# A two-layer graph kernel: the stacks of queries and keys with one copy less, staged in their own space

**Trace summary.** The page is one execution under the profiler, slowest core; times in us unless marked ns, Lnnn a source line. Parts: engine busy times, 40 slices in busy tenths (PEclk is TensorE's granted clock), DMA queues, the critical chain, the costliest instruction groups (busy, mean ns, idle before and its releaser), DMA issues.

```text
span 5124.4 us, 119656 instructions
## 1 busy us (share of the span) xinstructions
PE 4668.1 (91%) x43020; PEld 4039.5 (79%) x43020; DVE 3152.7 (62%) x5794; ACT 2907.0 (57%) x5415; POOL 1219.8 (24%) x1383
## 2 busy tenths in 40 slices
PE   3899989999799997999979999799997998979998
PEld 2788878888688786887868878688786887868877
DVE  2564856548565594645946459464694646946478
ACT  2553856439464494644946449364593635936368
POOL 1022420224102241023410234103341034310343
PEclk9999999999999998999989999899998999989999
DMA  8322242231412315023150231502315024151241
GB/s 288 72 114 65 58 97 53 110 85 39 113 38 109 93 38 121 26 106 93 40 123 22 106 93 41 122 22 105 101 34 125 18 105 101 38 122 42 82 108 54
DMA packets 136563, 425.52 MB, mean 83 GB/s; under 512 B 25856, under 2 KB 49024, under 8 KB 132352
## 3 DMA queue, kind: packets, MB, share of 16 engines
q1 hardware_dynamic: 113200, 353.38, 22.9%
q0 software_dynamic: 22736, 64.00, 5.6%
HBM read 236.01 MB, written 30.28 MB: 52 GB/s over the span
## 4 chain that ended last, share of the span: by engine, by line
issue 45%; PE 30%; POOL 8%; SPq 7%; DMA 6%; DVE 2%; ACT 1%; POOLq 0%; DVEq 0%; ACTq 0%
PE ps L1041 13%; SPq L361 7%; PE ps L1057 7%; PE ps L1027 6%; DMA arena<-stg 3%; POOL stat L431 2%; DMA A<-in_adj 1%; POOL O L673 1%; POOL X L669 1%; POOL O L657 1%; PE ps L957 1%; POOL stat L429 1%; PE ps L958 1%; PE ps L959 1%; DVE stg L470 1%
## 5 line engine op out<-in xcount | busy, mean ns | idle before, releaser
L900 DVE CUSTOM_DVE_ANT_0 T<-ps,A 128x1024 f32<-128x1024 f32 x1184 | 1438.9, 1216 | 154.5 <-PE ps L1029 106.1
L768 ACT ACTIVATE T<-T,nmax 128x1024 f32<-128x1024 f32 x1280 | 1475.6, 1157 | 78.7 <-DVE nmax L900 78.5
L1041 PE MATMUL ps<-ident,T 128*128 128x128 f32 x10240 | 1381.2, 279 | 1.7 <-ACT T L768 1.5
L1041 PEld LDWEIGHTS ps<-ident,T 128*128 128x128 f32 x10240 | 1174.0, 142 | 249.7 <-ACT T L768 101.1
L1027 PE MATMUL ps<-arena 96*128 96x512 f32 x2560 | 1027.3, 451 | 165.6 <-DMA arena<-stg 122.8
L912 DVE COPY PT<-ps 128x512 f32<-128x512 f32 x1088 | 747.6, 687 | 493.5 <-PE ps L1041 487.7
L799 ACT COPY PT<-ps 128x512 f32<-128x512 f32 x1280 | 753.8, 589 | 366.2 <-PE ps L1041 349.4
L1057 PEld LDWEIGHTS ps<-PT,V 128*48 128x48 f32 (+1 forms) x20480 | 768.7, 116 | 116.7 <-issue 106.3
L1057 PE MATMUL ps<-PT,V 128*48 128x128 f32 (+1 forms) x20480 | 853.6, 275 | 4.9 <-DVE O L932 4.9
L1027 PEld LDWEIGHTS ps<-arena 96*128 96x128 f32 x2560 | 443.1, 197 | 220.6 <-issue 155.8
L745 ACT ACTIVATE stg<-ps,small 128x512 fp32r<-128x512 f32 x176 | 115.0, 686 | 677.3 <-DMA arena<-stg 483.9
(11 more groups left out here) (97 smaller groups left out, 6684.5 us busy)
## 6 DMA issues: line engine op xcount, KB each, us to landing
arena<-split_ff SPq DMA_DIRECT2D x96, 768.0 KB, 14.3
A<-in_adj SPq DMA_DIRECT2D x120, 512.0 KB, 3.7
arena<-stg SPq DMA_DIRECT2D x344, 128.0 KB, 5.1
wqk<-split_qk SPq DMA_DIRECT2D x100, 384.0 KB, 6.1
arena<-stg SPq DMA_DIRECT2D x160, 192.0 KB, 6.7
arena<-stg POOLq DMA_DIRECT2D x232, 128.0 KB, 5.0
arena<-stg POOLq DMA_DIRECT2D x128, 192.0 KB, 6.0
wv<-split_v SPq DMA_DIRECT2D x17, 1152.0 KB, 8.9
```

Of the source, the lines that this page charges most:

```text
L768: nc.scalar.activation(T[:, s % TS, :], T[:, s % TS, :], ACT.Exp, bias=nmax[:, t, h:h + 1], scale=-1.0, accum_out=rsum[:, t, h:h + 1]).the ...
L900: nc.vector.tensor_tensor_reduce(T[:, s % TS, :].rearrange("p (a n) -> p a n", a=2), ps[:, 2 * (s % 2):2 * (s % 2) + 2, :], adj_rows(l, t) ...
L1041: mm = pe.transpose(ps[:, pt_bank(l, i, part), k * P:(k + 1) * P], T[:, i % TS, kk * P:(kk + 1) * P], ident[:])
```

**Old kernel.**

| | before |
|---|---|
| time, median of 3 runs | 5133.95 us (5128.12 to 5142.86) |
| profiled execution | 5126.23 us, span 5124.4 us |
| PE / PEld busy | 4668.1 us (91%) / 4039.5 us (79%) |
| DVE / ACT / POOL busy | 3152.7 us (62%) / 2907.0 us (57%) / 1219.8 us (24%) |
| DMA | 425.52 MB, mean 83 GB/s |
| copies arena<-stg issued by SP / by POOL | 504 / 360 |

**Task.**

```python
# layer 0 (x: 8 x 1024 x 384, adj: 8 x 1024 x 1024), h = 8 heads, dh = 48
q, k, v = (split_heads(x @ w + b) for w, b in ((wq, bq), (wk, bk), (wv, bv)))
scores = jnp.einsum('bhqd,bhkd->bhqk', q, k) * dh ** -0.5 + adj[:, None]
ctx = jnp.einsum('bhij,bhjd->bhid', jax.nn.softmax(scores, axis=-1), v)
x1 = rmsnorm(x + merge(ctx) @ wo + bo, alpha1, gamma1)
y = rmsnorm(x1 + silu(x1 @ w1 + b1) @ w2 + b2, alpha2, gamma2)
x = layernorm(x + y)
# layer 1, 12 heads of 32
scores = jnp.einsum('bhqd,bhkd->bhqk', q, k) / sqrt(32) + beta * adj[:, None]
scores = where(adj[:, None] > 0, scores, -9e15)
x = layernorm(x + merge(softmax(scores) @ v))
```

**Modification.**

- First layer: the query stack becomes [low; high], and the second key stack [zeros; low]. The key's low part is copied once, not twice; GpSimd writes the zeros into 48 rows of the second key stack. The product low times low is thereby left out.
- The V tiles 4 to 7 come after all query and key units, not between them.
- Staging: two units of each layer keep the staging tile, the last unit of the first layer stages in `O`, and the others stage in the space of the last heads' stacks in `arena`. The copies into that space wait for the copies out of it. Each unit has semaphores of its own.
- The weights of the next batch's query and key units 0 and 1 are loaded when the last row tile of the second layer's attention begins, those of 2 and 3 after its last masked sum, and V's after the last transpose, as all were before.
- The second layer's adjacency rows use the other of the two `A` slots.

```diff
 UNITS = ([("x", k, 0) for k in range(KT)] + [("qk", u, 0) for u in range(2)] + [("v", t, 0) for t in range(TPC - 1)]
          + [("x", k, 1) for k in range(KT)] + [("v", TPC - 1, 0)] + [("qk", u, 1) for u in range(2)]
-         + [unit for j in range(QT - TPC) for unit in (("qk", 2 + j, 0), ("qk", 2 + j, 1), ("v", TPC + j, 1))])
+         + [("qk", u, c) for u in range(2, QK) for c in range(NC)] + [("v", t, 1) for t in range(TPC, QT)])
...
     if layer == 0:
-        return [(0, 1, 0), (0, 1, 48), (1, 2, 0), (1, 2, 48)] if is_k else [(0, 0, 0), (1, 0, 48)]
+        return [(0, 1, 0), (0, 1, 48), (1, 2, 48)] if is_k else [(1, 0, 0), (0, 0, 48)]
...
+IN_STG = ((0, 3), (0, 4), (1, 4), (1, 5))
+HOME = ({4: (0,), 5: (1, 2)}, {4: (0, 1), 5: (2, 3)})
...
-        def first_weights(sp, l):
-            for u in range(4):
+        def qk_weights(sp, l, us):
+            for u in us:
                 sp.dma_start(f32(wqk[:, u, :]), d_qk[l, u // 2, u % 2]).then_inc(wqk_in[u], 16)
+
+        def v_weights(sp, l):
             sp.dma_start(f32(wv[:]).rearrange("p h k n -> p (h k n)"), d_v[l]).then_inc(wv_in, 16)
...
             wait_alone(eng, proj_done, b * 2 * PROJ + l * PROJ + done("qk", u, 1))
+            for held in HOME[l].get(u, ()):
+                for queue in range(2):
+                    wait_alone(eng, stacked[queue][held], unit_count(b, l, held, queue))
             for row, n, part, blk, h, at, queue in stack_dmas(l, m, is_k):
...
-                                  ).then_inc(stacked[queue][stack_sem(l, m, is_k)], 16)
+                                  ).then_inc(stacked[queue][u], 16)
...
-            if (l, u) != (1, QK - 1):
-                return stg[:, u % 2, part, :]
-            return wqk[:, 2:4, :].rearrange("p i n -> p (i n)")[:, 0:N] if part else o_space(0).bitcast(F32R)
+            if (l, u) in IN_STG:
+                return stg[:, IN_STG.index((l, u)) % 2, part, :]
+            if (l, u) == (0, QK - 1):
+                return o_space(part).bitcast(F32R)
+            block, h = (u, HEADS[0] - 2) if l == 0 else (u // 2, HEADS[1] - 4 + 2 * (u % 2))
+            c = (block * HEADS[l] + h + part) * N
+            return arena[:, c:c + N]
...
-            return o_space(1) if l == 1 and t == 0 else A[:, (t + 1) % AS, :]
+            return o_space(1) if l == 1 and t == 0 else A[:, (t + 1 - l) % AS, :]
...
-                    if l == 1:
-                        wait_stacks(sp, b, l, KT - 1, 1)
                     for t in range(1, QT):
...
+                        wait_alone(sp, sum_ready, b * NSTEP + NSTEP - HEADS[1])
+                        sp.wait_ge(mask_ready, b * QT + QT)
+                        qk_weights(sp, 0, range(2))
                         store_and_next(sp, b, QT - 3)
                         sp.wait_ge(sum_ready, b * NSTEP + NSTEP)
+                        qk_weights(sp, 0, range(2, 4))
                         wait_alone(sp, pt_ready, b * 2 * NSTEP + 2 * NSTEP)
-                        first_weights(sp, 0)
+                        v_weights(sp, 0)
...
                 for u in range(QK):
                     copy_stacks(pool, b, 0, u, 1)
+                    if u == 0:
+                        first = 2 * HEADS[0] * N
+                        nc.gpsimd.memset(f32(arena[0:HD[0], first:first + (HEADS[0] - 2) * N]), 0.0).then_inc(zeros_ready, 1)
+                nc.gpsimd.memset(f32(arena[0:HD[0], first + (HEADS[0] - 2) * N:first + HEADS[0] * N]), 0.0
+                                 ).then_inc(zeros_ready, 1)
...
-                    if c == 0 and m > 0 and (l, i) != (1, QK - 1):
-                        wait_stacks(act, b, l, m - 1, is_k)
+                    if c == 0 and (l, i) == (0, QK - 1):
+                        act.wait_ge(o_free, b + 1)
...
                             for q in range(2):
-                                wait_stacks(pe, b, l, head_tile(l, h), q)
+                                wait_unit(pe, b, l, 2 * head_tile(l, h) + q)
+                            if l == 0 and h == 0:
+                                pe.wait_ge(zeros_ready, b * 2 + 1)
+                            if l == 0 and head_tile(l, h) == KT - 1:
+                                pe.wait_ge(zeros_ready, b * 2 + 2)
```

More of the change, by code:

```diff
@@ L120, in stack_dmas, with unit_copies @@
     return out
[L123 to L133, removed]
+def unit_copies(layer, u, queue):
+    return 16 * sum(d[-1] == queue for d in stack_dmas(layer, u // 2, u % 2))
 def gnn_kernel(nc, x, adj, wq0, bq0, wk0, bk0, wv0, bv0, wo, bo, w1, b1, w2, b2, al1, ga1, al2, ga2,
@@ L222, in gnn_kernel @@
         proj_done = sem("proj_done")
-        stacked = [[sem(f"stacked_{w}_{e}") for w in ("q", "k", "last")] for e in ("sync", "gpsimd")]
+        stacked = [[sem(f"stacked{u}_{e}") for u in range(QK)] for e in ("sync", "gpsimd")]
+        o_free = sem("o_free")
+        zeros_ready = sem("zeros_ready")
         adj_in = [sem(f"adj_in{i}") for i in range(AS)]
@@ L361, in copy_stacks, with wait_unit, unit_count @@
                     eng.dma_start(f32(dst), f32(staging(l, u, part)[row:row + n, :])
-                                  ).then_inc(stacked[queue][stack_sem(l, m, is_k)], 16)
[L364 to L368, removed]
+                                  ).then_inc(stacked[queue][u], 16)
+        def wait_unit(eng, b, l, u):
+            for queue in range(2):
+                eng.wait_ge(stacked[queue][u], unit_count(b, l, u, queue))
+        def unit_count(b, l, u, queue):
+            first, second = (unit_copies(i, u, queue) for i in (0, 1))
+            return b * (first + second) + (first if l == 0 else first + second)
         def o_space(i):
@@ L564, in _ @@
                         sp.wait_ge(split_out[q], 16 * piece_outs(q))
-                    first_weights(sp, 0)
+                    qk_weights(sp, 0, range(4))
+                    v_weights(sp, 0)
             for q in range(3):
@@ L569, in _ @@
             with sp.Fori(0, B) as b:
+                sp.sem_inc(o_free, 1)
                 for l in (0, 1):
@@ L574, in _ @@
                         sp.wait_ge(ao_ready, b * QT + QT)
-                        first_weights(sp, l)
+                        qk_weights(sp, l, range(4))
+                        v_weights(sp, l)
                         sp.wait_ge(x_ready, b * QT + QT)
@@ L749, in _ @@
                 hi_unit(0, 0, n)
+            for q in range(3):
+                act.wait_ge(split_out[q], all_split(q))
             def hi_tr(b, k):
@@ L795, in _ @@
                             if i == PTS // 2:
-                                for q in range(2):
-                                    wait_stacks(act, b, l, KT - 1, q)
+                                for l_, u in IN_STG:
+                                    if l_ == l:
+                                        wait_unit(act, b, l, u)
                             nc.scalar.copy(PT[:, pt_slot(i), 0:4, :],
@@ L908, in _ @@
                             if i == PTS // 2:
-                                for q in range(2):
-                                    wait_stacks(dve, b, l, KT - 1, q)
+                                for l_, u in IN_STG:
+                                    if l_ == l:
+                                        wait_unit(dve, b, l, u)
                             nc.vector.tensor_copy(PT[:, pt_slot(i), 4:8, :],
@@ L929, in _ @@
                             t, h0 = g * G // HEADS[l], g * G % HEADS[l]
+                            if l == 0 and g == 0:
+                                wait_unit(dve, b, 0, QK - 1)
                             dve.wait_ge(recip_ready, b * NGROUP + GROUP0[l] + g + 1)
```

**After the run.** Change in run time: -1.8%.

The kernel after takes 5035.01 us (median of 4 runs, 5032.93 to 5043.16), the kernel before 5131.03 us beside it: ratio 0.9815, 95% interval 0.9802 to 0.9829. That is 96 us less, 12 us per batch, where the prediction had 128 and 16. It lies inside the predicted range of 4955 to 5065.

A forecast was written before the change was run, and what follows sets the result against it. The prediction took the copies that build the query and key stacks as the bound where the change acts. Seven batches at 16 us, the first at 8 and 8 for the second layer made 128 us, so 5006 us, range 4955 to 5065.

The forecast's parts named there:

- The bottleneck: First layer's projection stage: the copies that build the query and key stacks bound it, DMA engines 96% busy at 194 GB/s.
- The copy saved: First layer's key stacks: the keys' low part copied once, 1.57 MB less at 194 GB/s, about 8 us per batch.
- Early weights: Between batches: first weights issued before attention's last row tile ends, taking 8 of 8.3 us idling in seven of eight batches.
- Waits for staging removed, V last: Projection stage: new staging and V tiles last remove waits for staging, but with DMA engines full give little by themselves.
- The chain of times: First layer: copies start near 1981, not 1990, attention near 2014, not 2036.5; head 5 waits some 6, 16 of 22 us stay.
- The second layer: Second layer: copies as much as before at 0.96 busy; a gain of 1 us per batch, 8 us in all.
- The way to slower: GpSimd's zero writes hold back its copies, low-clock TensorE waits longer at head 5: 3 us per batch beyond savings, 5160 us.

**Why the prediction was right, and which terms were not.**

The main cause of the gain is the saved copy. With the second copy of the keys' low part left out and zeros written in its place, and nothing else changed, the kernel before takes 5046.75 us (ratio 0.9832); with that copy put back and the zeros taken out, the kernel after takes 5123.64 us (ratio 0.9989); as it stands it takes 5035.01 us (ratio 0.9815). That is 86 us and 89 us by the ratios, 11 us per batch, of a gain of 96 us. The forecast was 128 us; that it came within a third of this is partly luck, since the saved copy was put at 64 us, too low, and the early weights at 56 us, far too high.

**The bottleneck.** That the copies that build the stacks bound the first layer's projection stage was right: with nothing but the second copy of the keys' low part taken out of the kernel before, that stage fell from 59.9 to 51.2 us. The second layer shows the same another way. With both late weight tiles of a stage in front of all copies, TensorE went through the second layer's projection in 33.6 us, 32.0 of them busy, where it had taken 47.8 us, and attention then took 9.6 us longer than in the kernel after, on stacks that were not there yet.

**The copy saved, 8 us per batch.** The saving was real and its size too small: 11 us measured. The prediction divided 1.57 MB by the rate of the stage's fullest stretch, 194 GB/s with the DMA engines 96% busy. Over the whole projection stage the kernel before moved 151 GB/s, which would make 10.4 us, but that mean takes in some 14 us before the first copy is issued. Why 11 us came out stays open. The 1.57 MB are also ten copies fewer to issue, five of them SyncE's, which issued almost without a pause at 1.3 us a copy; whether the bytes or the number of copies count, no run shows.

**Early weights, 8 us in seven batches, 56 us.** This is the step that failed most. With the weights of the next batch late again the kernel after took 5044.54 us, 9.5 us more, with intervals that overlap a little, and in the profiled executions the batches follow each other at the same distance (618.4 and 618.5 us). So some 9.5 us, or nothing, stand where 56 were put. The prediction took the whole idling of 8.3 us before a batch's first projection for a wait for weights, which the profile did not say: it had put it down to "issue", that is, to nothing it shows. In the kernel after, the weights are issued 13 us ahead and more, and 5.4 to 6.1 us of idling remain. They go where the loop's turn does not end: with two batches in each turn the idling stands at three places and not seven, and the kernel takes 4998.26 us (ratio 0.9731). The Trainium skill says of this, in "Runtime: NRT & Kernel Launch", section "Instruction fetch mechanics", that a taken branch whose target is not in the fetched pages forces a fetch before execution can go on. The runs agree with that as far as where the idling stands; that it is a fetch, no run here shows.

**Waits for staging removed, V last: little by itself.** The sum was right, the reason was not. The prediction said that full DMA engines leave little to gain; little came out because a gain and a loss met. The V tiles at the end are a loss, since 5007.59 us are measured with the old order of V, 27 us less (ratio 0.9749). With the old order the kernel is 43 us by the ratios below the kernel before with the saved copy alone (0.9832). Less some 9 us for the early weights, about 34 us are left, mostly for the new staging: a difference, and not a run of its own. TensorE now comes to units 4 and 5, the last query and key tiles, sooner, and their weight tiles are queued behind the copies of units 0 and 1; its wait for weight tiles grew from 59.1 us to 183.0 us. With these two tiles issued ahead of the copies the kernel takes 4978.86 us, 56 us less, and then the order of V makes no difference (4974.07 us). The prediction had counted the bytes ahead of the adjacency rows, 33 us, the weight tiles among them, and not asked when these tiles themselves come.

**The chain of times.** The prediction let copies start 9 us earlier in a batch, attention 22 us earlier, and then wait 6 us at head 5. In the batch whose timeline is shown copies can start 3 us earlier (unit 0 is staged 23.4 us after the last output of the batch before, against 26.3 us) and attention 9 us earlier (63.9 against 73.1 us); on the mean of seven batches the first copy is issued 1 us and attention starts 8 us earlier. At head 5 TensorE waits 0.2 us: the last stacks have landed by 2013.1, after V's last tiles, and TensorE comes to head 5 at 2013.45. So 8 us and another 3.6 us within attention stand where 16 were forecast.

**The second layer, 1 us per batch.** Small, as forecast, but not a gain and for another reason: its projection stage is 5.2 us longer, with weight tiles that come late (the stage takes 42.1 us with these ahead of the copies, against 47.8), and its attention 4.5 us shorter, which no run explains.

**The way to slower.** GpSimd's writes of zeros cost some 17 us in all by the ratios (5020.47 us without them in the batches, 0.9782), far less than the copy saves. That they hold back the copies, as the prediction had it, is not shown, and the long wait at head 5 did not come. GpSimd was not quite as idle as the prediction put it: 7.2 us busy of 32 in the fullest stretch, its issuing of copies included.

**What to carry to other kernels.**

Before a load's wait is counted as gained, look what the profile names as its releaser: idling put down to "issue" need not go when the load comes early. When an engine is sped up, ask for every load that it meets sooner where it stands in its queue; here two small weight tiles behind a row of copies were worth 56 us, as a swap of two lines. Where a queue of copies is the bound, taking copies away paid in three different surroundings (86, 89 and 94 us). Reordering in front of it paid where an engine stood still for a small load, and beyond that, with the adjacency rows and both tiles in front, it only moved the wait to the stacks and was worth nothing or less (4985.82 and 4996.86 us, against 4978.86).

**What the runs showed of the hardware.**

- The end of a loop's turn costs TensorE 5.4 to 6.1 us of idling in the kernel after, and going through half as many turns saved 37 us of 5035 (ratio 0.9731 against 0.9815).
- TensorE's granted clock was 0.82 and 0.81 on the mean, between its two levels of 1.2 and 2.4 GHz, in the two stretches of the kernel after where it idles 12 of 29 and 10 of 27 us, and 1.00, the upper level throughout, in the second layer's projection stage with both weight tiles ahead of all copies, where it works 32.0 of 33.6 us. A 512 column matmul right after 5 to 11 us of idling, at a granted clock of 0.50, the lower level, is listed with 0.77 to 0.79 us, and one at the upper level with 0.39 us, so an idling costs more than its own length.
- DMA engines at a busy share of 0.96 to 1.05 moved 194 to 239 GB/s in these stages; the removal of 1.57 MB per batch was worth 11 to 12 us per batch in three pairs of kernels (86, 89 and 94 us by the ratios), more than these rates would have it (7 to 8 us).
- A weight tile of 384 KB issued behind ten copies on SyncE's queue landed 13.0 us after its issue; the tiles issued before the copies began landed after 3.6 to 4.4 us.
